# The GRU step's small tiles moved from SBUF to PSUM, and the reset-gate seeding moved behind the scan

**Trace summary.** The page is one execution under the profiler, slowest core; times in us unless marked ns, Lnnn a source line. Parts: engine busy times, 40 slices in busy tenths (PEclk is TensorE's granted clock), DMA queues, the critical chain, the costliest instruction groups (busy, mean ns, idle before and its releaser), DMA issues.

```text
span 509.4 us, 33367 instructions
## 1 busy us (share of the span) xinstructions
PE 480.5 (94%) x14726; PEld 375.8 (74%) x14726; DVE 392.5 (77%) x1695; ACT 222.9 (44%) x986; POOL 100.3 (20%) x521
## 2 busy tenths in 40 slices
PE   8999999999999999999999999999999999999897
PEld 6666667777777777777777777777677777777676
DVE  2666667777888778887889778887788878897675
ACT  2333344444444444444444444454444444444341
POOL 1122222222221122222222122222221212222100
PEclk9999999999999999999999999999999999999999
DMA  5700000000000000000000010000000000000000
GB/s 163 288 5 5 5 24 4 5 5 14 15 4 6 14 25 5 3 6 15 24 5 5 4 35 5 5 5 14 26 4 5 5 14 15 4 5 10 19 1 21
DMA packets 6242, 10.67 MB, mean 21 GB/s; under 512 B 1105, under 2 KB 5457, under 8 KB 5842
## 3 DMA queue, kind: packets, MB, share of 16 engines
q1 hardware_dynamic: 6098, 8.55, 5.1%
HBM read 7.50 MB, written 1.05 MB: 17 GB/s over the span
## 4 chain that ended last, share of the span: by engine, by line
PE 56%; DVE 35%; issue 5%; ACT 4%; POOL 0%; POOLq 0%; DVEq 0%
PE ps_r L710 19%; DVE cand_in L491 8%; DVE turned_r L489 7%; DVE cand_out L500 6%; DVE hid L516 6%; PE ps_z L710 5%; PE ps_gu L781 5%; PE ps_hn L705 5%; PE ps_r L690 4%; DVE upd_mul L505 4%; ACT hid L403 3%; PE ps_gu L777 3%; PE ps_gu L855 3%; PE ps_moe L804 3%; PE ps_gi L735 2%
## 5 line engine op out<-in xcount | busy, mean ns | idle before, releaser
L397 ACT ACTIVATE cand_mul<-turned_r 128x8 f32<-128x8 f32 x256 | 55.5, 217 | 197.7 <-DVE turned_r L489 197.4
L365 POOL TENSOR_TENSOR hist<-hid,ones 128x8 f32<-128x8 f32 x256 | 53.6, 209 | 380.1 <-DVE hid L516 380.1
L489 DVE STREAM_TRANSPOSE turned_r<-ps_r 128x64 f32<-128x64 f32 x256 | 63.9, 249 | 82.9 <-PE ps_r L710 79.8
L710 PE MATMUL ps_r<-w_hh,hid 128*8 128x64 f32 x4096 | 106.4, 221 | 22.0 <-DVE hid L516 18.1
L710 PEld LDWEIGHTS ps_r<-w_hh,hid 128*8 128x8 f32 x4096 | 61.8, 94 | 78.0 <-DVE hid L516 72.1
L710 PE MATMUL ps_z<-w_hh,hid 128*32 128x64 f32 x4096 | 110.1, 224 | 0.0
L705 PE MATMUL ps_hn<-w_hh,hid 128*4 128x64 f32 x4096 | 104.4, 219 | 0.4 <-issue 0.4
L710 PEld LDWEIGHTS ps_z<-w_hh,hid 128*32 128x32 f32 x4096 | 88.2, 143 | 0.0
L491 DVE STREAM_TRANSPOSE cand_in<-ps_hn 128x64 f32<-128x64 f32 x256 | 76.5, 299 | 0.6 <-PE ps_hn L705 0.6
L505 DVE STREAM_TRANSPOSE upd_mul<-z_rows 128x64 f32<-128x64 f32 x256 | 75.3, 294 | 0.2 <-ACT z_rows L400 0.2
L705 PEld LDWEIGHTS ps_hn<-w_hh,hid 128*4 128x4 f32 x4096 | 70.4, 87 | 0.6 <-issue 0.5
(11 more groups left out here) (111 smaller groups left out, 448.0 us busy)
## 6 DMA issues: line engine op xcount, KB each, us to landing
gate_up<-in_gu SPq DMA_DIRECT2D x1, 2048.0 KB, 8.2
x_pre<-in_x_c SPq DMA_DIRECT2D x8, 128.0 KB, 2.1
down<-in_dn SPq DMA_DIRECT2D x1, 1024.0 KB, 9.5
x_res<-in_x_c SPq DMA_DIRECT2D x8, 128.0 KB, 2.0
out_c<-out_sb SPq DMA_DIRECT2D x8, 128.0 KB, 1.7
w_hh<-in_w_hh SPq DMA_DIRECT2D x1, 768.0 KB, 6.0
w_ih<-in_w_ih SPq DMA_DIRECT2D x1, 512.0 KB, 4.3
w_ih<-in_w_ih SPq DMA_DIRECT2D x1, 256.0 KB, 4.7
```

What stands on the lines that cost most here:

```text
L489: nc.vector.transpose(turned_r[:, :], ps_r[:, 0:BLOCK]).then_inc(r_turned, 1)
L710: last = nc.tensor.matmul(gate_round(ps, quad, steps), hid_in_round(s, k, steps), gate_cols(w_hh, k, gate, quad), start=False, stop=True, ...
```

**Timings so far.**

| | us |
|---|---|
| median of three runs | 511.21 |
| lowest and highest | 510.52, 513.57 |
| the profiled execution | 511.11 |
| its span in the trace | 509.4 |
| TensorE busy (matmul) | 480.5 (94%) |
| VectorE busy | 392.5 (77%) |
| ScalarE busy | 222.9 (44%) |
| GpSimd busy | 100.3 (20%) |
| chain that ended last | PE 56%, DVE 35%, issue 5%, ACT 4% |

**Task.**

```python
def cell(h, x):
    gi = x @ W_ih + b_ih
    gh = h @ W_hh + b_hh
    i_r, i_z, i_n = jnp.split(gi, 3, axis=-1)
    h_r, h_z, h_n = jnp.split(gh, 3, axis=-1)
    r = jax.nn.sigmoid(i_r + h_r)
    z = jax.nn.sigmoid(i_z + h_z)
    n = jnp.tanh(i_n + r * h_n)
    h_new = (1.0 - z) * n + z * h
    return (h_new, h_new)
...
x = x + _L0_ffn_ref(_L0_cond_ref(cond_2048, x, ...), ...)
x = x + _L1_ffn_ref(_L1_cond_ref(x, cond_2048[:, None, :], L1_cond_b), ...)
```

**Patch.** Three tiles lose their own SBUF storage and become column ranges of PSUM banks. turned_r (the turned r sums) and cand_mul (the first scan's multipliers) lie in the bank of ps_r, cand_out (the first scan's result) in the bank of ps_hn. The matmuls that seed ps_r for the next two steps wait for the first scan (arg_ready) instead of for the turn of r (r_turned), and stand behind the interleaved work of the step instead of ahead of it.

```diff
--- before.py
+++ after.py
@@ -81,11 +81,8 @@
 
 
         hid = [sb(f"hid{i}", [P, (2 * ROUND - 1) * HID + 2]) for i in range(2)]
-        turned_r = sb("turned_r", [P, BLOCK])
         z_rows = sb("z_rows", [P, BLOCK])
-        cand_mul = sb("cand_mul", [P, 3 * HB])
         cand_in = sb("cand_in", [P, (STEPS - 1) * 3 * HB + 3 * BLOCK])
-        cand_out = sb("cand_out", [P, 3 * HB])
         upd_mul = sb("upd_mul", [P, 3 * BLOCK])
         gi_rz = sb("gi_rz", [P, 2 * D])
         hist = [sb(f"hist{i}", [P, HALVES, P]) for i in range(2)]
@@ -123,6 +120,9 @@
         ps_r = bank("ps_r", [P, 512])
         ps_hn = bank("ps_hn", [P, 512])
         ps_z = bank("ps_z", [P, 512])
+        turned_r = ps_r[:, BLOCK:2 * BLOCK]
+        cand_mul = ps_r[:, 2 * BLOCK:2 * BLOCK + 3 * HB]
+        cand_out = ps_hn[:, BLOCK:BLOCK + 3 * HB]
         ps_gi = bank("ps_gi", [P, 512])
         ps_gu = bank("ps_gu", [P, 512])
         ps_t = bank("ps_t", [P, 512])
@@ -671,21 +671,21 @@
 
                 if pair == 0:
                     pe.wait_ge(gi_ready, GI_COPIES * (q + 1))
-                last = input_round(q, pair, 0, ps_r, r_turned, PAIR)
+                last = input_round(q, pair, 0, ps_r, arg_ready, PAIR, 1)
                 if pair == STEPS // PAIR - 1:
                     last.then_inc(gi_r_used, 1)
 
             def input_z(q, rnd):
 
-                last = input_round(q, rnd, 1, ps_z, z_rows_ready, ROUND)
+                last = input_round(q, rnd, 1, ps_z, z_rows_ready, ROUND, 1)
                 if rnd == ROUNDS - 1:
                     last.then_inc(gi_used, 1)
 
-            def input_round(q, rnd, gate, ps, emptied, steps):
+            def input_round(q, rnd, gate, ps, emptied, steps, each):
 
                 n = STEPS * q + steps * rnd
                 if runs_after(n, 1):
-                    pe.wait_ge(emptied, n)
+                    pe.wait_ge(emptied, each * n)
                 for quad in range(QUADS):
                     last = nc.tensor.matmul(gate_round(ps, quad, steps),
                                             ident[:, B * steps * rnd:B * steps * (rnd + 1)],
@@ -864,8 +864,6 @@
                     next_round = gru and left == 0 and after[0] < CHUNKS
                     if gru:
                         gru_step(c, s)
-                    if gru and (s + 1) % PAIR == 0 and n_after < T:
-                        input_r(n_after // STEPS, n_after % STEPS // PAIR)
                     if moe0:
                         moe0_part(c - 1, s, gru)
                     if moe1:
@@ -881,6 +879,8 @@
                     if not moe0 and not gru and s in LONE_WARM_UPS:
                         for _ in range(LONE_WARM_UPS[s]):
                             keep_warm()
+                    if gru and (s + 1) % PAIR == 0 and n_after < T:
+                        input_r(n_after // STEPS, n_after % STEPS // PAIR)
                     if next_round:
                         input_z(*after)
 
```

**Predicted.** The prediction took the recurrence to bound some 140 unloaded steps and TensorE's queue the others. It summed 511.2 - 1.4 (shorter ScalarE reads) - 0.3 (seeding moved) = 509.5 us, range 503 to 514.

**After the run.** Run time went down by 1.4%.

The changed kernel took 504.00 us (median of 4 runs, 503.63 to 506.63) against 511.22 us before (510.52 to 513.57): the ratio is 0.9862, with a 95% interval of 0.9816 to 0.9908. It is 7.2 us, or 1.4%, faster. The profiled execution took 503.63 us, its span in the trace is 501.9 us, and TensorE's granted clock was 1.0 (2.4 GHz) as before.

What follows compares the result with a forecast made beforehand.

Steps and rivals of the forecast that it cites:

- the likeliest case: Whole kernel: a time within 1% of the one before, chance 0.54; faster by over 1% had 0.30, slower 0.16.
- The prediction gave the move 0.3 us: Seeding moved back, 8 matmuls as before: expert work starts some 0.3 us earlier in odd steps, perhaps sparing ScalarE collisions.
- the change takes no work from TensorE, so those steps can't gain: Steps other than the some 140 unloaded ones of 256: TensorE's queue is the limit there, so no gain.
- ScalarE's reads: Sigmoid of r and tanh on 8 columns: about 177 ns out of PSUM against 217 out of SBUF, 40 ns less.
- Neither stands alone: Sigmoid of r and tanh end beside VectorE's turns; the second scan waits for both, saving 0 to 10 ns a step.
- The unloaded step: Some 140 of 256 steps, limited by the recurrence: sums of r, two turns, scan, tanh, scan.
- The estimate of 1.4 us for the tiles: Upper end of 0 to 1.4 us saved: 0 to 10 ns in each of some 140 unloaded steps.
- VectorE's writes to PSUM, taken as free: VectorE's turns and scans: no row shows the cost of writing PSUM, so the difference was taken as nothing.
- The feared 30 ns each: Turns and scans writing PSUM, or two engines on one bank: 60 ns in 140 steps, 8.4 us, giving 519.6 us.

**Why the prediction was right or wrong.**

The forecast of 509.5 us, with a range of 503 to 514, held the 504.0 us that were measured, but the likeliest case was within 1%, and the time fell by 1.4%. The direction was right for a reason that carried almost none of the gain, and it is luck that the range held: no term of the prediction leads to 504 us.

**The main cause, missed by its size.** The seeding, the 8 matmuls that put the inputs' share into the reset gate's sums for the next two steps, moved behind the step's interleaved work, and that is all of the gain that the runs resolve. With only the seeding moved and its wait put on the first scan, tiles left in SBUF, the kernel took 504.54 us beside 503.68 us for the whole change and 510.54 us before, on the same chip. The 255 intervals between the hidden states took 463.3 us, against 470.4 us before and 463.3 us with the whole change. The prediction gave the move 0.3 us, for expert work that starts some 0.3 us earlier and might spare ScalarE a collision. In the step looked at closely it started 0.20 us earlier, but what the move brings is TensorE's own time. In the 127 steps behind a seeding, TensorE began to load the new hidden state 118 ns after it was there before and 67 ns with the change, which makes 6.5 of the 7.1 us by which the 255 intervals shortened.

**The step that failed: "the change takes no work from TensorE, so those steps can't gain".** No matmul was taken away, but TensorE's queue also holds gaps, and the order changed them. At the old place the seeding had to wait until VectorE had turned the r sums out of the tile that it overwrites. In one such step its weight loads began 0.05 us after those of the z gate ("the z loads") ended, and 0.06 us after the turn was over. Where a seeding of the same shape at the same place went to another bank and needed no wait, its loads began 0.11 us before the z loads ended, the steps behind a seeding took 1832 ns in place of 1878 with the wait, and the kernel took 505.3 us (with the inputs' share of the reset gate left out). That is some four fifths of the gain.

The rest, 10 ns between 1832 and the 1822 of the change, is the place, and some 3 of these are waits that were left at the chunk starts. In the step looked at closely, what TensorE's queue spends on the seeding and on gaps between weight loads is 0.40 us before, 0.31 us without the wait and 0.30 us with the change. The hidden state waited for TensorE (over 60 ns) in 76 of the 127 steps behind a seeding, in 56 of them behind a seeding that met input products of the next chunk; with the change this was so in 24. There time lost in the queue delayed the next hidden state: in one such step TensorE took up the new state 130 ns after it was there before, and some 50 ns after it, the least that occurs, with the change.

**A wait is not a cost by itself.** With the seeding moved but TensorE still waiting for the turn of r at the old place, the kernel took 504.5 us: the passage from the narrow z matmuls (32 weight columns; those of the reset gate and the seeding have 8) to full-width ones (128 columns) took 0.07 us without a wait too, and the turn was over by then. The wait cost only where narrow work could have followed narrow work. And a place without a wait can be worse: between the expert matmuls and the input products the seeding made the kernel 2.3% slower than before (522.8 us), with a gap in the weight loads of 0.12 us on the way into the narrow group in one step, 0.33 us behind matmuls of 256 columns, and 0.11 us on the way out. The Trainium skill, "TensorEngine Tiling (Array Packing)", section Key Properties, says that changing the tiling mode drains TensorE. The trace agrees: the loads of the narrow groups of a step, which write four 32-partition quarters, overlap by 51 to 56 ns, those of full-width matmuls by about 80 ns, and every passage between the two kinds has a gap, of 67 to 71 ns behind the z loads, 111 to 112 ns behind the seeding and 120 ns or more on the way into narrow work. That the drain is all of such a gap is not shown.

**ScalarE's reads: right in sign, near in size.** The prediction put the saving at 40 ns for the sigmoid of r and for the tanh. They fell by 55 ns (217 to 162) and by 33 (218 to 185). The Trainium skill, "ScalarE: Activation LUTs", section "Step-by-step: what each stage is for", says that PSUM is the lower-latency destination for ScalarE. The rows agree: the sigmoid, which moved on both sides, gained 22 ns more than the tanh, which only reads PSUM.

**"Neither stands alone": right.** The sigmoid of r ends beside VectorE's turn of h_n, and the tanh beside its turn of z. After the change the first scan started 97 ns after the end of the sigmoid in place of 58, and the second scan 65 ns after the tanh in place of 39, on average: the saving turned into slack. The unloaded step stayed at 1.80 us. The estimate of 1.4 us for the tiles is not resolved by the runs (0.9 us between the medians, inside the intervals, and 0 to 0.6 us between the stretches).

**VectorE's writes to PSUM, taken as free.** They cost 15 ns in the turn of r (249 to 264) and 7 ns in the scan (208 to 215). On average none of it reached the step: the turn of h_n starts 225 ns after the turn of r in both kernels, and the second scan follows the first at 499 ns in both. The feared 30 ns each, which would have made 519.6 us, did not come.

**What the tiles did need.** With tiles in PSUM the seeding waits for the scan. With that wait at the old place the kernel took 572.2 us (one run), 12% more than before, as TensorE stood 0.56 us in the median seeding step. The move was what made the tiles affordable, and it is worth more than they are.

**What to carry to other kernels.**

An instruction's place in TensorE's queue is a cost of its own. Put narrow matmuls next to narrow ones, and one that waits for another engine behind work that doesn't, above all where the queue is what delays the next step. When a change shortens one of two branches that end together, look for the gain elsewhere in the diff: here a reordering that looked like a side condition was all that the runs resolve. To see such gaps, read the weight loads (PEld) and not the matmuls' modelled busy time, which showed TensorE at 94% before and after.

**What the runs showed beside this.**

The start-up differed by 2.7 us between two runs of one kernel. The first new hidden state came at 11.5 us in one profiled run of the changed kernel and at 14.2 us in the other (spans 501.9 and 504.0 us), while the 255 intervals behind it took 463.3 and 462.7 us. In this late start the first 16 input-product matmuls took 3.77 us in all, and 3.67 us in another late start, of the kernel with the seeding moved alone, against 2.05 us in the profiled runs of the kernel before and after; the rows give 1.00 for the clock in that stretch, and why these matmuls were slower stays open. So the stretch between first and last hidden state separates the kernels here more sharply than the medians do.

The gaps in TensorE's weight loads were far more regular than expected. Over 60 to 440 us of the trace before, over nine in ten of the passages from the z loads to full-width loads lay between 67 and 71 ns, and all from the seeding to full-width loads between 111 and 112 ns. From full-width loads into a narrow group it was never under 120 ns.
